# Turning the score columns so that all rows of one score lie together, and sending sixteen rows per transfer

## The chip, the cores and the metric

The kernel runs on one core of a Trainium2 chip. The metric is the device time of one execution in microseconds. Before the change three runs took 732.06, 734.3 and 736.8 us; the median is 734.3 us.

## What is computed

The input is `x` of 128 batches, each 128 nodes by 128 features, and a 128 x 128 adjacency matrix `adj` that all batches share. Two blocks are added onto `x`, one after the other, each fed with a layer norm of the running `x` followed by a maximum with 0.

```python
h = jnp.maximum(_layernorm(x), 0.0)
x = x + L0(h)      # two graph layers, then LSTMs over windows of 1, 2, 3 and 4 nodes
h = jnp.maximum(_layernorm(x), 0.0)
x = x + L1(h)      # graph attention
# L0: h = relu(adj @ (h @ Wg0 + bg0)); h = relu(adj @ (h @ Wg1 + bg1));
#     for p in 1..4: the last hidden state of an LSTM over each window of p nodes
#     is written to the last node of that window
# L1: Wh = h @ W;  s1 = Wh @ a1;  s2 = Wh @ a2
#     e[b,i,j] = leaky_relu(s1[b,i] + s2[b,j]), -inf where adj[i,j] == 0
#     out = softmax_j(e) @ Wh
```

The change concerns how the attention gets `s1` and `s2`, two numbers per node and batch, from columns (a node per partition) into rows that can be spread over all 128 partitions.

## The kernel before, in words

**Streams and groups.** The 128 batches are cut into 16 groups of eight. Stream A has eight groups and stream B has eight (`ROUNDS`), and the two are half a round apart. The order of all work is written out: the tables `START`, `LOOP` and `END` list the items of each stream, and the strings of letters A and B merge them into one list, `PROGRAM`. Every engine walks this one list in order and does its own part of each item (`pe_item`, `act_item`, `dve_item`, `pool_item`, `sp_item`). Nothing is reordered at run time, so an instruction that waits holds up all that stands behind it on its engine. The engines meet through semaphores.

**Items of a group.** `load.0` and `res.0` are loads of the same rows of `x` on SyncE's queue: one into `x_norm` (for the first norm) and one into `x_res` (for the sum). `n.*` is the first norm: statistics on VectorE (L688, L695), the reciprocal root on GpSimd (L914 to L919; in the first and last round L909), scaling on ScalarE (L606). `U`, `H`, `M`, `R` are the graph layers. `g`, `q`, `o`, `x` are the gate products of ten LSTM steps on TensorE (L513, L514, L525 for the window's inputs, L538, L539, L546 for the hidden state), `f`, `i`, `c`, `t`, `w`, `h`, `l` the elementwise parts; `h` and `l` write the high and low halves of the hidden state (`t_hi`, `t_lo`) that L538 and its neighbours multiply. `T` adds the block's result onto `x_res` and gives `xm`, `m.*` is the second norm, `V` and `W` make `WhX`. The product L475 belongs to `H`.

**The attention scores.** `WhX` holds 131 words for each of the eight batches of a group: `s1`, `s2`, the 128 columns of `Wh`, and a 1. In the first seven rounds the scores are spread out by way of memory. This is the piece that the change touches:

- `turn.0` on VectorE (L808): the first four words of each batch, 8 x 4 = 32 columns, are transposed in blocks of 32 x 32 into `turned`. Each block of 32 partitions (a `QUARTER`) of `turned` then holds 32 rows of 32 nodes. With the batch as the outer index, row `4 b + n` is word `n` of batch `b`; `n` is 0 for `s1` and 1 for `s2`, and 2 and 3 are not used.
- `rows.0` on SyncE's queue (`spread_rows`): first the prefill of `prob` (the buffer `hn`) with the transposed mask (L959), then, when the turn is done, the prefill of `others` (the buffer `hT`) with the mask (L962). Then eight transfers from L966, one for each score and quarter, write eight rows of 32 nodes each into `score_rows` in memory. Each adds 16 to `rows_out`, so a group adds 128.
- `mask.0` and `mask.2` on GpSimd (L934): when `rows_out` has 128 more for the group and the prefill has landed, the rows are read back, spread over 128 partitions and added onto the prefilled buffers. `mask.0` (into `hT`) brings `s2` and `mask.2` (into `hn`) brings `s1`.
- `top`, `turn.1`, `tops.0` find the largest score per row and spread it in the same way (L806 turns, L973 sends four transfers of eight rows, L975 reads them back). `leaky`, `sub`, `exp` and `out` finish the attention, and `store.0` writes the group (L951).

**The queue of SyncE.** All issues stand in the order of `PROGRAM` too. Around a spread of stream B this is: L959, L962, the eight issues of L966, the store of stream A's last group (L951, waits for `xo_a`), the load `x_norm_a` of a coming group (L940, waits until the norm before has read the buffer), and the load `x_res_a` (L946). Around a spread of stream A nothing follows for some 20 us.

**The queue of GpSimd.** Around stream A's spread it holds `mask.0` of A, a piece of A's first norm, `mask.2` of A, a piece of B's second norm (`neg_mean_b` first), and another of A's first norm.

Of the kernel before, what the change touches and what calls it, by code (L numbers as in the profile page):

```python
# [11 lines left out]
P = 128  # L12
# [6 lines left out]
GB = 8  # L19
# [5 lines left out]
QUARTER = 32  # L25
# [15 lines left out]
S1, S2 = 0, 1  # L41
# [94 lines left out]
def split(item):  # L136
    kind, _, number = item.partition(".")
    return kind, int(number) if number else 0
# [71 lines left out]
def build(nc, x, early, bg1, late, lstm, out, score_rows):  # L210
    ctx = ExitStack()
    with ctx:
# [41 lines left out]
        for s in range(STREAMS):  # L254
            S = Stream()
            S.s = s
            c = "ab"[s]
# [118 lines left out]
        def by_batch(ap, b=GB):  # L376
            return ap.rearrange("p (b c) -> p b c", b=b)
# [11 lines left out]
        def tile(ap, step):  # L389

            n = width_of(step)
            if STEPS[step][2] is not None:
                return ap[:, 0:n]
            return ap[:, 0:n].rearrange("p (a w c) -> p a w c", c=RUN, a=GB // RUN)
# [23 lines left out]
        def wait_emptied(eng, S, block):  # L418
            eng.wait_ge(S.emptied[block.engine], block.emptying)
# [296 lines left out]
        def dve_item(dve, S, g, item):  # L716
            kind, k = split(item)

            def block(name):
                return S.block[name, split(name)[1], g]  # L720
# [8 lines left out]
            elif kind == "H":  # L729

                b = block(item)
# [6 lines left out]
            elif kind == "M":  # L738
                b = block(item)
# [6 lines left out]
            elif kind == "r":  # L746
                b = block(f"R.{k}")
# [5 lines left out]
            elif kind == "T":  # L753
                b = block(item)
# [28 lines left out]
            elif kind in ("w", "h", "l"):  # L783
                gate = S.gate[scratch(k)]
                final = STEPS[k][1] == STEPS[k][0] - 1
                o, t = tile(gate[:, O, :], k), tile(gate[:, G, :], k)
# [14 lines left out]
            elif kind == "turn":  # L801

                wait_emptied(dve, S, S.block["W.2", 2, g])
                if k == 1:
                    dve.wait_ge(S.top_ready, 2 * g + 2)
                    nc.vector.transpose(S.turned[:, :], S.top[:, :]).then_inc(S.turned_tops, 1)  # L806
                    return
                nc.vector.transpose(S.turned[:, :], S.WhX[:, :, 0:QUARTER // GB]).then_inc(S.turned_ready, 1)  # L808
            elif kind == "add":
                s = by_batch(half(S.prob, k), BB)  # L810
                first = S.WhX[:, k * BB:(k + 1) * BB, S1:S1 + 1].to_broadcast([P, BB, P])
                if not spreads(g):
                    b = block(f"S.{k}")
# [9 lines left out]
            elif kind == "top":  # L823
                s = half(S.others if spreads(g) else S.prob, k)
                c = slice(k * BB, (k + 1) * BB)
# [24 lines left out]
            elif kind == "out":  # L850
                b = block(item)
# [7 lines left out]
                for n in range(lo, hi):  # L859
                    c = slice(n * P, (n + 1) * P)  # L860
# [43 lines left out]
        def pool_norm(pool, N, g, piece):  # L904
            if piece in (6, 7) and at_edge(g):
                h = piece - 6
                c = slice(h * BB, (h + 1) * BB)
                pool.wait_ge(N.var_ready, 2 * g + h + 1)
                nc.gpsimd.tensor_tensor(N.rstd[:, c], N.var[:, c], neg_half[:, c], ALU.pow).then_inc(N.rstd_ready, 1)  # L909
            elif piece in (6, 7):  # L910
                h = piece - 6
                c = slice(h * BB, (h + 1) * BB)
                pool.wait_ge(N.moments_ready, 2 * g + h + 1)
                nc.gpsimd.tensor_scalar(N.neg_mean[:, c], N.mv[:, c, 0], -1.0, None, ALU.mult)  # L914
                nc.gpsimd.tensor_scalar(N.var[:, c], N.mv[:, c, 1], EPS, None, ALU.add).then_inc(N.var_ready, 1)
                pool.wait_ge(N.var_ready, 2 * g + h + 1)
                nc.gpsimd.tensor_tensor(N.rstd[:, c], N.var[:, c], neg_half[:, c], ALU.pow).then_inc(N.rstd_ready, 1)
                pool.wait_ge(N.rstd_ready, 2 * g + h + 1)
                nc.gpsimd.tensor_tensor(N.shift[:, c], N.neg_mean[:, c], N.rstd[:, c], ALU.mult)\  # L919
                    .then_inc(N.shift_ready, 1)  # L920

        def pool_item(pool, S, g, item):
            kind, k = split(item)
            if kind == "n":
                pool_norm(pool, S.norm[0], g, k)
            elif kind == "m":
                pool_norm(pool, S.norm[1], g, k)
            elif kind == "mask" and k in (0, 2):

                pool.wait_ge(S.rows_out, (g + 1) * 128)  # L930
                rows, score, prefilled, came = ((S.others, S2, S.others_masked, S.others_in) if k == 0 else
                                                (S.prob, S1, S.masked, S.rows_in))
                pool.wait_ge(prefilled, (g + 1) * 16)
                nc.gpsimd.dma_start(rows[:, :], score_rows[S.s, score].rearrange("b t -> (b t)").unsqueeze(0)  # L934
                                    .to_broadcast([P, COLS]), accum_op=ALU.add).then_inc(came, 16)
# [17 lines left out]
        def spread_rows(sp, S, g):  # L953

            to, there = score_rows[S.s], S.rows_out
            if g == 0:
                sp.wait_ge(mask_ready, 3)
            wait_emptied(sp, S, S.block["V.1", 1, g])
            sp.dma_start(by_batch(S.prob[:, :]), maskT[:, :].unsqueeze(1).to_broadcast([P, GB, P]))\  # L959
                .then_inc(S.masked, 16)  # L960
            sp.wait_ge(S.turned_ready, g + 1)
            sp.dma_start(by_batch(S.others[:, :]), mask[:, :].unsqueeze(1).to_broadcast([P, GB, P]))\  # L962
                .then_inc(S.others_masked, 16)
            for n in (S1, S2):
                for r in range(0, P, QUARTER):
                    sp.dma_start(to[n, :, r:r + QUARTER], S.turned[r + n:r + QUARTER:QUARTER // GB, :])\  # L966
                        .then_inc(there, 16)

        def spread_tops(sp, S, g):
            to, there = score_rows[S.s, 2], S.tops_out  # L970
# [7 lines left out]
        def sp_item(sp, S, g, item):  # L978
            if item == "rows.0":
                spread_rows(sp, S, g)  # L980
            elif item == "tops.0":
                spread_tops(sp, S, g)
            if item == "load.0" and g < ROUNDS:
                load_norm(sp, S, g)
            elif item == "res.0":
                load_res(sp, S, g)
            elif item == "store.0" and g < ROUNDS - 1:
                store(sp, S, g)
            elif item == "store.0":
                for lo, hi in TRIPLES:  # L990
                    store(sp, S, g, lo, hi)
# [26 lines left out]
        @block.gpsimd  # L1018
        def _(pool):
            pool.memset(ones[:, :], 1.0).then_inc(fills, 1)  # L1020
            pool.memset(neg_half[:, :], -0.5).then_inc(fills, 1)
            pool.memset(ident[:, :], 0.0).then_inc(fills, 1)
            for S in (A, B):
                pool.memset(S.WhX[:, :, ONE:WX], 1.0).then_inc(fills, 1)
            for S in (A, B):
                pool.memset(S.top[:, :], 0.0).then_inc(fills, 1)
            pool.wait_ge(fills, FILLS)
            pool.affine_select(out=ident[:, :], in_=ident[:, :], compare_op=ALU.not_equal, fill=1.0, base=0,
                               pattern=[[-1, P]], channel_multiplier=1).then_inc(diag_ready, 1)
            walk(pool, pool_item)  # L1030
# [9 lines left out]
        @block.vector  # L1040
        def _(dve):
            walk(dve, dve_item)
# [50 lines left out]
```

## Time and profile before

| what | value |
|---|---|
| median of three runs | 734.3 us |
| the profiled execution | 734.34 us |
| its span | 732.5 us |
| TensorE busy | 711.8 us, 97% |
| VectorE busy | 647.8 us, 88% |
| ScalarE busy | 596.1 us, 81% |
| GpSimd busy | 140.9 us, 19% |
| score-row transfers (L966) | 112, 1.0 KB each |

The span runs from the first to the last instruction that the profiler recorded; the execution's own time has 1.8 us around it. The profile names the engines PE (TensorE), DVE (VectorE), ACT (ScalarE), POOL (GpSimd) and SP (SyncE); a `q` behind the name is the engine's queue, and PEld is the load of weights. The busy time of TensorE includes modelled ends of its products. A group of instructions is given as line, engine, operation and output<-inputs. In a timeline the first column is the start, the second how long the instruction or the merged group lasted, and the brackets hold the idle time of the engine before it and what ended it. The rows of a steady period are taken from the middle of the run, where one round of both streams takes about 87 us.

### The profile page before, as it was taken

Reading aid. Unit: us, or ns where it says so; the run is one execution under the profiler, and the core shown is the slowest. Engines: PE = TensorE matmul, PEld = TensorE weight load, DVE = VectorE, ACT = ScalarE, POOL = GpSimd, SP = SyncE. Lnnn points to the kernel's source line nnn. Section 1 sums busy time; section 2 is a strip of 40 time slices with the busy share of each in tenths; the row PEclk is TensorE's granted clock in tenths of the full one; section 3 lists DMA queues with packets and bytes.
Section 4 is the critical chain, followed back from the end, with each engine's and each line's share of the span. In section 5 each row is a group of like instructions: output and inputs, shape, how many; then the busy total and the mean of one; then the engine's idle time right before and its main releaser. Section 6 shows DMA issues by size and latency. Waiting matters only on the chain.

```text
span 732.5 us, 13986 instructions
## 1 busy us (share of the span) xinstructions
PE 711.8 (97%) x4674; PEld 641.3 (88%) x4674; DVE 647.8 (88%) x1908; ACT 596.1 (81%) x1345; POOL 140.9 (19%) x248
## 2 busy tenths in 40 slices
PE   7999999999999999999999999999999999999986
PEld 4888989998988989799898899899998898988975
DVE  4978888999888999889899898899988899878998
ACT  4876886978969699696988969798896978987754
POOL 2102011123140420404112141211313021020020
PEclk9999999999999999999999999999999999999999
DMA  8110104213543233614444234622355323365212
GB/s 253 47 30 1 54 5 115 62 57 62 168 120 84 64 91 109 144 58 89 115 113 110 68 60 128 160 59 59 59 163 132 81 62 70 102 153 108 59 30 59
DMA packets 88967, 65.26 MB, mean 89 GB/s; under 512 B 4800, under 2 KB 83008, under 8 KB 88896
## 3 DMA queue, kind: packets, MB, share of 16 engines
q1 hardware_dynamic: 84432, 49.20, 23.7%
q0 software_dynamic: 4032, 14.68, 10.9%
q8 instruction: 38, 0.62, 0.4%
q10 hardware_dynamic: 432, 0.48, 0.3%
q14 instruction: 33, 0.27, 0.1%
HBM read 41.11 MB, written 8.56 MB: 68 GB/s over the span
## 4 chain that ended last, share of the span: by engine, by line
PE 40%; DVE 23%; ACT 16%; SPq 8%; DMA 6%; issue 4%; POOL 3%; DVEq 0%; POOLq 0%
SPq L966 7%; ACT gates_a L637 4%; PE ps_a L513 4%; PE ps_a L525 4%; DMA x_norm_a<-in_x 4%; PE ps_a L514 4%; ACT hn_b L606 3%; ACT gates_b L637 3%; PE ps_b L513 3%; PE ps_b L525 3%; PE ps_b L514 3%; PE ps_b L538 2%; PE ps_b L452 2%; PE ps_b L539 2%; PE ps_b L546 2%
## 5 line engine op out<-in xcount | busy, mean ns | idle before, releaser
L637 ACT ACTIVATE gates_a<-ps_a,bias 128x256 f32<-128x256 f32 (+2 forms) x312 | 156.9, 564 | 34.3 <-PE ps_a L546 25.6
L637 ACT ACTIVATE gates_b<-ps_b,bias 128x256 f32<-128x256 f32 (+2 forms) x312 | 158.4, 564 | 26.1 <-PE ps_b L546 23.0
L513 PE MATMUL ps_a<-h_hi_a,W_hi 128*128 128x256 f32 (+2 forms) x312 | 106.9, 356 | 0.1
L513 PE MATMUL ps_b<-h_hi_b,W_hi 128*128 128x256 f32 (+2 forms) x312 | 104.5, 347 | 1.2 <-DVE xo_b L861 0.6
L514 PE MATMUL ps_b<-h_hi_b,W_lo 128*128 128x256 f32 (+2 forms) x312 | 99.0, 329 | 0.0
L514 PE MATMUL ps_a<-h_hi_a,W_lo 128*128 128x256 f32 (+2 forms) x312 | 98.4, 328 | 0.0
L525 PE MATMUL ps_b<-h_lo_b,W_hi 128*128 128x256 f32 (+2 forms) x312 | 73.1, 330 | 0.0
L525 PE MATMUL ps_a<-h_lo_a,W_hi 128*128 128x256 f32 (+2 forms) x312 | 72.9, 329 | 0.0
L538 PE MATMUL ps_b<-t_hi_b,W_hi 128*128 128x256 f32 (+2 forms) x192 | 64.4, 341 | 4.8 <-DVE t_hi_b L797 4.8
L513 PEld LDWEIGHTS ps_b<-h_hi_b,W_hi 128*128 128x128 f32 x312 | 58.9, 189 | 8.4 <-DVE h_lo_b L749 1.2
L513 PEld LDWEIGHTS ps_a<-h_hi_a,W_hi 128*128 128x128 f32 x312 | 58.9, 189 | 7.9 <-issue 2.1
L538 PE MATMUL ps_a<-t_hi_a,W_hi 128*128 128x256 f32 (+2 forms) x192 | 63.4, 337 | 1.5 <-DVE t_hi_a L797 1.5
L514 PEld LDWEIGHTS ps_a<-h_hi_a,W_lo 128*128 128x128 f32 x312 | 59.0, 189 | 6.6 <-issue 3.1
L514 PEld LDWEIGHTS ps_b<-h_hi_b,W_lo 128*128 128x128 f32 x312 | 59.0, 189 | 4.1 <-issue 0.5
L643 ACT ACTIVATE gates_b<-cell_b 128x512 f32<-128x512 f32 (+2 forms) x88 | 45.7, 519 | 16.9 <-DVE cell_b L781 11.3
L539 PE MATMUL ps_b<-t_hi_b,W_lo 128*128 128x256 f32 (+2 forms) x192 | 58.7, 312 | 0.0
L539 PE MATMUL ps_a<-t_hi_a,W_lo 128*128 128x256 f32 (+2 forms) x192 | 58.4, 311 | 0.0
L525 PEld LDWEIGHTS ps_b<-h_lo_b,W_hi 128*128 128x128 f32 x312 | 51.1, 188 | 5.0 <-DVE h_lo_b L749 0.3
L525 PEld LDWEIGHTS ps_a<-h_lo_a,W_hi 128*128 128x128 f32 x312 | 51.0, 189 | 4.8 <-DVE h_lo_a L800 0.2
L643 ACT ACTIVATE gates_a<-cell_a 128x512 f32<-128x512 f32 (+2 forms) x88 | 45.5, 517 | 8.5 <-DVE cell_a L781 7.3
L546 PE MATMUL ps_a<-t_lo_a,W_hi 128*128 128x256 f32 (+2 forms) x192 | 52.3, 313 | 0.0
L546 PE MATMUL ps_b<-t_lo_b,W_hi 128*128 128x256 f32 (+2 forms) x192 | 52.1, 312 | 0.0
(179 smaller groups left out, 1792.9 us busy)
## 6 DMA issues: line engine op xcount, KB each, us to landing
x_res_b<-in_x SPq DMA_DIRECT2D x8, 512.0 KB, 7.3
x_res_a<-in_x SPq DMA_DIRECT2D x8, 512.0 KB, 6.4
x_norm_b<-in_x SPq DMA_DIRECT2D x7, 512.0 KB, 5.9
x_norm_a<-in_x SPq DMA_DIRECT2D x7, 512.0 KB, 5.3
hn_b<-maskT SPq DMA_DIRECT2D x7, 512.0 KB, 3.6
hT_b<-mask SPq DMA_DIRECT2D x7, 512.0 KB, 3.6
hT_b<-score_rows POOLq DMA_DIRECT2D x7, 512.0 KB, 7.1
hn_b<-score_rows POOLq DMA_DIRECT2D x7, 512.0 KB, 5.3
```

What stands on the lines that cost most here:

```text
L452: last = mm(S.ps[b.bank][:, n * P:(n + 1) * P], lhs[:, c:c + P], rhs, start=(n == 0), stop=True, skip_group_check=True)
L513: mm(ps, W_hi[:, p - 1, 0, c], x_hi, start=True, stop=False)
L514: mm(ps, W_lo[:, p - 1, 0, c], x_hi, start=False, stop=False)
L525: last = mm(ps, W_hi[:, p - 1, 0, c], x_lo, start=False, stop=(at == 0))
L538: mm(ps, W_hi[:, p - 1, 1, c], h_hi, start=False, stop=False)
L539: mm(ps, W_lo[:, p - 1, 1, c], h_hi, start=False, stop=False)
L546: mm(ps, W_hi[:, p - 1, 1, c], h_lo, start=False, stop=True).then_inc(S.filled, 1)
L606: last = nc.scalar.activation(N.y[:, c], N.x[:, c], ACT.Relu, bias=N.shift[:, b:b + 1], scale=N.rstd[:, b:b + 1])
L637: nc.scalar.activation(S.gate[scratch(k)][:, gate, 0:w], S.ps[b.bank][:, 0:w], ACT.Tanh, bias=bias[:, c:c + 1], scale=1.0 if gate == G els ...
L643: nc.scalar.activation(S.gate[scratch(k)][:, G, 0:w], S.cell[scratch(k)][:, 0:w], ACT.Tanh, scale=0.5)\
L966: sp.dma_start(to[n, :, r:r + QUARTER], S.turned[r + n:r + QUARTER:QUARTER // GB, :])\
```

## The change

The transposition reads its 32 columns with the word as the outer index and the batch as the inner one. Row `8 n + b` of each quarter of `turned` is then word `n` of batch `b`, so rows 0 to 7 are `s1` of the eight batches and rows 8 to 15 are `s2`. One transfer for each quarter takes all sixteen: `score_rows[S.s, 0:2]`, with score and batch merged into one index of 16 rows, is the destination. Four transfers go per group where there were eight, and the wait of GpSimd for them counts 64 for a group in place of 128. The bytes, the destination addresses and the order of all items are as before.

```diff
@@ dve_item, turn.0
-                nc.vector.transpose(S.turned[:, :], S.WhX[:, :, 0:QUARTER // GB]).then_inc(S.turned_ready, 1)
+                nc.vector.transpose(S.turned[:, :], S.WhX[:, :, 0:QUARTER // GB].rearrange("p b c -> p c b"))\
+                    .then_inc(S.turned_ready, 1)
@@ pool_item, mask.0 and mask.2
-                pool.wait_ge(S.rows_out, (g + 1) * 128)
+                pool.wait_ge(S.rows_out, (g + 1) * 64)
@@ spread_rows
-            for n in (S1, S2):
-                for r in range(0, P, QUARTER):
-                    sp.dma_start(to[n, :, r:r + QUARTER], S.turned[r + n:r + QUARTER:QUARTER // GB, :])\
-                        .then_inc(there, 16)
+            scores = score_rows[S.s, 0:2].rearrange("n b t -> (n b) t")
+            for r in range(0, P, QUARTER):
+                sp.dma_start(scores[:, r:r + QUARTER], S.turned[r:r + 2 * GB, :]).then_inc(there, 16)
```

## Rows read from the trace of the kernel before

**Rows 1.** Busy time of one period: stretch, TensorE, its weight loads, VectorE, ScalarE, GpSimd.

```profile
292.00:379.00 87.00, 85.30 (x574) 78.02 (x573) 77.82 (x230) 73.59 (x170) 19.92 (x36) 1.00 0.40 98
```

**Rows 2.** Waits, whole run: engine and line, releaser, us in total, times, longest.

```profile
DVE stats_a L688 <- DMA x_norm_a<-in_x: 9.1, 5, 2.6
...
ACT hn_b L606 <- POOL shift_b L919: 14.3, 7, 2.7
...
PE ps_b L538 <- DVE t_hi_b L797: 4.8, 5, 1.7
```

**Rows 3.** Timeline of VectorE and ScalarE, 288 to 300 us.

```profile
288.07 0.61 DVE L861 SCALAR_TENSOR_TENSOR xo_a<-ps_a,rsum_a,xm_a 128x128 f32<-128x128 f32 x2
...
289.52 1.64 ACT L606 ACTIVATE hn_a<-x_norm_a,shift_a,rstd_a 128x128 f32<-128x128 f32 x4
...
296.52 0.48 ACT L643 ACTIVATE gates_b<-cell_b 128x336 f32<-128x336 f32 x1 [0.85 <-DVE cell_b L781]
...
299.05 0.49 DVE L688 BATCH_NORM_STATS2 stats_a<-x_norm_a 128x6 f32<-128x128 f32 x2 [2.56 <-DMA x_norm_a<-in_x]
...
299.98 0.33 DVE L797 CAST t_hi_b<-gates_b 128x336 fp32r<-128x336 f32 x1
```

**Rows 4.** Timeline of SyncE's queue, the same stretch.

```profile
286.29 6.49 SPq L966 DMA_DIRECT2D score_rows<-turned_b  x8
292.83 0.44 SPq L951 DMA_DIRECT2D out_x<-xo_a  x1
293.31 0.58 SPq L940 DMA_DIRECT2D x_norm_a<-in_x  x1
```

**Rows 5.** Single lines: shortest/median/longest in ns, first and last start.

```profile
L966 SPq DMA_DIRECT2D score_rows<-turned_b x56: 604/605/1624, 115.1 to 640.2; - x56
...
L973 SPq DMA_DIRECT2D score_rows<-turned_b x28: 286/295/317, 135.9 to 654.4; - x28
...
L808 DVE STREAM_TRANSPOSE turned_b<-WhX_b x7: 202/205/207, 114.2 to 634.2; 128x32 f32<-128x32 f32 x7
```

**Rows 6.** Timeline of TensorE, an undisturbed place and the late one.

```profile
242.57 1.02 PE L475 MATMUL ps_b<-U_b,early_sb 128*128 128x512 f32 x2
243.03 0.71 PE L513 MATMUL ps_a<-h_hi_a,W_hi 128*128 128x336 f32 x1
243.58 0.32 PE L514 MATMUL ps_a<-h_hi_a,W_lo 128*128 128x336 f32 x1
...
297.64 1.02 PE L475 MATMUL ps_a<-U_a,early_sb 128*128 128x512 f32 x2
...
300.62 0.32 PE L539 MATMUL ps_b<-t_hi_b,W_lo 128*128 128x336 f32 x1
```

**Rows 7.** Timelines of ScalarE and SyncE's queue, the first period with this wait.

```profile
202.25 1.63 ACT L606 ACTIVATE hn_a<-x_norm_a,shift_a,rstd_a 128x128 f32<-128x128 f32 x4
...
205.33 0.58 SPq L940 DMA_DIRECT2D x_norm_a<-in_x  x1
```

**Rows 8.** Timelines of GpSimd and VectorE, a spread of stream A.

```profile
250.72 0.93 POOL L934 DMA_DIRECT2D hT_a<-score_rows  x1 [8.30 <-DMA score_rows<-turned_a]
...
253.88 0.37 DVE L695 BATCH_NORM_AGGREGATE mv_b<-stats_b 128x2 f32<-128x6 f32 x4
...
254.97 0.23 POOL L914 TENSOR_SCALAR neg_mean_b<-mv_b 128x4 f32<-128x4 f32 x1
```

**Rows 9.** Timelines of four engines, the last spread of stream B.

```profile
640.79 0.38 DVE L695 BATCH_NORM_AGGREGATE mv_a<-stats_a 128x2 f32<-128x6 f32 x4
...
642.17 0.94 POOL L934 DMA_DIRECT2D hT_b<-score_rows  x1 [18.20 <-DMA score_rows<-turned_b]
643.19 0.23 POOL L914 TENSOR_SCALAR neg_mean_a<-mv_a 128x4 f32<-128x4 f32 x1
...
645.15 1.65 ACT L606 ACTIVATE hn_a<-xm_a,shift_a,rstd_a 128x128 f32<-128x128 f32 x4 [2.10 <-POOL shift_a L919]
...
646.85 0.65 PE L460 MATMUL ps_a<-ident,hn_a 128*128 128x128 f32 x4 [0.69 <-ACT hn_a L606]
```

**Rows 10.** DMA issues of the whole run: output<-input, count, size, median us to landing.

```profile
hT_a<-mask SPq DMA_DIRECT2D x7, 512.0 KB, 3.5
```

## The prediction

> **What bounds the kernel now.** I read the busy time by stretch first. In a steady period TensorE is busy for 85.30 of 87.00 us at full granted clock [rows 1], so a change elsewhere can only pay where it removes one of TensorE's few late starts. The list of waits is read next, TensorE's own before any other: the one that repeats is `ps_b L538` behind the cast `t_hi_b` of VectorE, 4.8 us in 5 places [rows 2]. The same list has VectorE waiting in 5 places, 9.1 us in all, for the load of `x_norm_a` [rows 2]. The timelines join the two. VectorE sits idle for 2.56 us ahead of `stats_a`, and the cast that TensorE wants is two instructions behind it [rows 3]. TensorE then starts `L538` with 1.7 us of idle, the longest of the five [rows 2].
>
> Why is the load late? The queue of SyncE shows it. It spends 6.49 us on the eight score-row transfers of stream B, then issues the store of `xo_a` and only then the load, at 293.31 [rows 4]. Nothing else held that load. `xo_a` was whole at 288.07 + 0.61 = 288.68, and the buffer `x_norm_a` was read for the last time at 289.52 + 1.64 = 291.16 [rows 3]. So L966 is on the path that sets the end, and it is there as issue time, not as bytes: one transfer carries eight rows of 128 bytes.
>
> **Part 1, the issues.** Eight transfers go per group, 14 groups, at 605 ns each [rows 5], and four come. The price of a sixteen-row transfer isn't in the trace. Two rows lie round it: 295 ns for `L973`, eight rows from neighbouring partitions, and 605 ns for `L966`, eight rows from every fourth partition [rows 5]. The new transfer reads neighbouring partitions, so I take about 0.3 us and keep 0.6 us. Single issues take longer today, up to 1624 ns, and with the gaps between them 8 x 0.605 = 4.8 us becomes 6.49 us; I leave 0.5 us of that in. The burst becomes 4 x 0.33 + 0.5, about 1.8 us, with a far end of 4 x 0.65 + 0.5 = 3.1 us. Either way it ends by 289.4, before the reader of `x_norm_a` is done at 291.16. The unknown price therefore does not enter the next step.
>
> **Part 2, the load of x_norm_a (5 periods).** With the queue free, the load goes out when ScalarE has read the old rows, at about 291.2 and not 293.31: 2.1 us sooner. A new wait of SyncE for ScalarE takes the place of the issue time. Behind it in the queue stands only the load of `x_res_a`, which also moves forward. Today the data come 299.05 - 293.31 = 5.74 us after the issue; kept as it is, they come at 296.95, and VectorE, idle since 299.05 - 2.56 = 296.49, loses 0.45 us. The other two things its next instructions need are there: the tanh of ScalarE ends at 296.52 + 0.48 = 297.00 [rows 3]. From the start of `stats_a` to the end of the cast it takes 299.98 + 0.33 - 299.05 = 1.26 us, so the cast is done at 298.2. TensorE would be free for it at 297.64 + 0.46 = 298.10, after the pair of L475 [rows 6]. It loses 0.15 us. This is the hardest of the five. The first has the load at 205.33 and its reader done at 202.25 + 1.63 = 203.88 [rows 7], 1.45 us to win; the four others wait (9.1 - 2.56) / 4 = 1.6 us on average.
>
> The worth of it is more than the idle time in the list. Undisturbed, the second matmul behind the pair of L475 starts 243.58 - 242.57 = 1.01 us after the pair; here it takes 300.62 - 297.64 = 2.98 us [rows 6]. That is 1.97 us lost for 1.7 us of idle, 0.27 us more for each. Five places give 4.8 + 5 x 0.27 = 6.15 us; less 0.15, **6.0 us**. If the load were no sooner on VectorE at all, this would be 0; if all is hidden, 6.15.
>
> **Part 3, the rows of stream A (7 groups).** GpSimd waits at the accumulating transfer `hT_a` for the rows, and four further pieces and `hn_a` are queued behind it before `neg_mean_b`. At 250.72 the rows let it go; `neg_mean_b` starts at 254.97 although its input `mv_b` was there at 253.88 + 0.37 = 254.25 [rows 8]. Rows that come some 3 us sooner win the 0.72 us of the difference, and no more, since `mv_b` is then the last to come. ScalarE waits for the result in 7 places, 14.3 us in all [rows 2], which becomes about 14.3 - 7 x 0.72 = 9.3. TensorE's list has no large wait behind these activations, so I take **0** for the time, and 5.0 us as the upper end.
>
> **Part 4, the rows of stream B in the last round.** GpSimd starts `hT_b` at 642.17; behind it is the norm of stream A, whose `mv_a` was ready at 640.79 + 0.38 = 641.17. It could follow at 641.2, not 643.19, which is 1.9 us of ScalarE's wait of 2.10 us and TensorE's idle of 0.69 us [rows 9]. With a restart like the one above I take **0.9 us**, between 0 and 1.9. The prefill that this transfer also waits for lands 3.5 us after its issue [rows 10], about when the earlier rows do. In the other periods stream B's rows lead a GpSimd that is busy with norms anyway, so nothing comes of them there.
>
> **Part 5, the turn.** The transposition writes as many elements as before, 202 to 207 ns [rows 5]; only the order in which its input is walked changes, a jump of 131 words at each element instead of at each fourth. I take 0; it cannot gain, since the element count is the same, and the upper price is in the last rival.
>
> **The sum** is 6.0 + 0 + 0.9 = 6.9 us. The profiled execution took 734.34 us (732.5 us of span and 1.8 us round it), and 734.34 - 6.9 = **727.4 us**. The median of the runs is 734.3 us, so it makes no difference which is taken.
>
> **Rivals.** (a) *ScalarE's earlier start counts too.* TensorE drains its banks through ScalarE, and some of the 5.0 us of part 3, and all 1.9 us of part 4, could arrive: 734.3 - 6.15 - 5.0 - 1.9 = 721.3 at the far end, and 734.3 - 6.15 - 2.5 - 1.9 = 723.8 with half of part 3. For it: ScalarE idles next to those places. Against: TensorE's row in the waits names VectorE, not ScalarE. Chance 0.17.
>
> (b) *The wait moves.* The load, sent sooner, could land later after its issue because store, load and residual load overlap in another way; if 1.3 us is lost there in each period, five times 1.3 is 6.5 us of VectorE's 9.1 and hardly more than 3 us of the gain is left: 731. Against: the store has 2.5 us of lead over the load (288.7 to 291.2), where it had 0.48 us. Chance 0.13.
>
> (c) *Nothing moves.* Issue time may follow the rows, 16 rows at twice 605 ns, four of which are as long as eight now; or the change does not shorten the queue for another reason. Then 734.3. The row against it is `L973`, 295 ns at the same size as `L966`. The Trainium skill speaks for this outcome: "DMA: Bandwidth & Descriptors", section "Issuing engines are not separate DMA queues", holds that the sequencer's time to initiate a DMA is usually small beside the DMA itself, by which halving the number of issues gives 734.3. Here the trace disagrees: 6.49 us of initiating stand ahead of a load whose data take 5.74 us. Chance 0.10.
>
> (d) *Slower.* The turn is the one instruction whose work per element changes. VectorE does it 14 times, directly ahead of copies that TensorE needs. If the wider jumps cost 0.5 us more each, 14 x 0.5 = 7.0 us eat the gain, and from there on it is slower; at 1.0 us more the time is 734.3 - 6.9 + 14.0 = 741.4. Against: the old order already jumps at every fourth element and takes 0.2 us for 32. Chance 0.06.
>
> The forecast itself has 0.54, and its own range is 725 to 729.5. **Range:** 723.5 (about half of rival a) to 732.5, which takes in rival b and leaves out c, d and the far part of a. About 1% (7.3 us) is what a measurement of this kernel can tell from no change, and 727.0 is that bound, just beside my forecast. Faster by over 1%: all of (a) and 0.23 of the 0.54, so 0.40. Within 1%: the other 0.31, (b) and (c), 0.54. Slower: 0.06.
>
> **What the profile after will show.** `L966` 28 times for each stream at 0.3 us (0.6 if the sixteen rows cost as the spread eight do), a burst of 1.5 to 3.1 us. SyncE waiting at L940 for ScalarE's `hn_a L606`. VectorE's wait for `x_norm_a` below 1 us in all, TensorE's `L538` below 0.5 us. GpSimd's waits for the rows of A some 3 us shorter each; ScalarE's for `shift_b` near 9.3 us. `L808` at 0.2 us. The prediction is wrong if the load of `x_norm_a` still reaches VectorE late, or if TensorE, freed at L538, stops somewhere else in the same period.

## The result, and the profile after

The changed kernel takes **724.48 us** (median of four runs, 723.42 to 724.87) against 733.72 us for the kernel before on the same chip (732.06 to 736.8). The ratio is 0.9888, 95% interval 0.9862 to 0.9914: faster by 9.2 us, where the prediction said 6.9 (727.4 us, range 723.5 to 732.5). The measured time lies inside that range and 0.5 us below the narrower 725 to 729.5 us that the forecast itself had. The same code built again gave 0.9879 (0.9855 to 0.9903).

The busy time by stretch is read first, as [rows 1] was for the kernel before: stretch, TensorE, its weight loads, VectorE, ScalarE, GpSimd, granted clock.

```profile
205.00:291.00 86.00, 86.00 (x583) 79.23 (x582) 79.08 (x235) 74.58 (x171) 20.23 (x36) 1.00 0.41 99
291.00:377.00 86.00, 86.00 (x582) 79.25 (x581) 79.07 (x238) 74.29 (x172) 20.54 (x36) 1.00 0.40 99
```

TensorE no longer has a gap in a steady period: 86.00 of 86.00 us at full granted clock, where it had 85.30 of 87.00. The chain of waits says the same from the other end. In the kernel before its engine line was the first below, with L966 as its largest single line; after the change it is the second.

```profile
PE 40%; DVE 23%; ACT 16%; SPq 8%; DMA 6%; issue 4%; POOL 3%; DVEq 0%; POOLq 0%
```

```profile
PE 90%; DVE 6%; ACT 2%; DMA 1%; issue 1%; SPq 0%; DVEq 0%
```

SyncE's queue after the change, the lines that answer to [rows 4] (start, duration, instruction):

```profile
284.38 2.96 SPq L967 DMA_DIRECT2D score_rows<-turned_b  x4
287.39 0.41 SPq L952 DMA_DIRECT2D out_x<-xo_a  x1
289.31 0.39 SPq L941 DMA_DIRECT2D x_norm_a<-in_x  x1
```

ScalarE and VectorE over the same stretch, the lines that answer to [rows 3]:

```profile
287.64 1.64 ACT L606 ACTIVATE hn_a<-x_norm_a,shift_a,rstd_a 128x128 f32<-128x128 f32 x4
...
294.14 0.47 DVE L781 SCALAR_TENSOR_TENSOR cell_b<-gates_b 128x336 f32<-128x336 f32 x1
294.53 0.47 DVE L688 BATCH_NORM_STATS2 stats_a<-x_norm_a 128x6 f32<-128x128 f32 x2
295.23 0.51 DVE L793 SCALAR_TENSOR_TENSOR gates_b<-gates_b 128x336 f32<-128x336 f32 x1 [0.22 <-ACT gates_b L643]
295.77 0.34 DVE L797 CAST t_hi_b<-gates_b 128x336 fp32r<-128x336 f32 x1
```

The burst lasts 2.96 us where it lasted 6.49, and SyncE is done with the store at 287.80. It then waits for ScalarE, which has read the old rows at 287.64 + 1.64 = 289.28; the load goes out at 289.31. `stats_a` follows its neighbour with no idle, where 2.56 us stood [rows 3]. TensorE, against [rows 6]:

```profile
295.75 1.02 PE L475 MATMUL ps_a<-U_a,early_sb 128*128 128x512 f32 x2
296.21 0.72 PE L538 MATMUL ps_b<-t_hi_b,W_hi 128*128 128x336 f32 x1
296.76 0.32 PE L539 MATMUL ps_b<-t_hi_b,W_lo 128*128 128x336 f32 x1
```

The second matmul behind the pair starts 296.76 - 295.75 = 1.01 us after it, the undisturbed pitch, where it was 2.98 us. The waits of the whole run have neither of the two rows of [rows 2] that named VectorE and TensorE (`stats_a`, `ps_b L538`); GpSimd's and ScalarE's are shorter:

```profile
POOL hT_a L935 <- DMA score_rows<-turned_a: 47.4, 7, 16.0
...
ACT hn_b L606 <- POOL shift_b L920: 13.0, 7, 1.9
```

**Where the 10.2 us between the two spans are.** I took the starts of B's first and last burst of score rows as marks. The profiled executions spent (before, after) 115.1 and 115.2 us ahead of the first, 520.0 and 512.0 us between the two, and 97.3 and 95.1 us from the start of the last to the end. Then I laid the matmuls of the two traces side by side, in their order, and noted where the distance grows:

| place (time in the trace before) | what it is | us won |
|---|---|---|
| 199 to 225, 280 to 305, 383 to 395, 460 to 500, 556 to 600 | L538 behind the load of `x_norm_a` | 0.93, 2.10, 0.89, 1.46, 1.65: 7.0 |
| 160 to 175, 258 to 265 | behind two of A's bursts, those longer than 6 us | 0.38, 0.66: 1.0 |
| 646 to 653 | behind B's last burst | 1.5 |
| 703 to 706 | TensorE's clock fell in the trace before, not in the one after | 0.8 |

The sum is 10.3, and 0.1 of it went in the stretch ahead of the first burst. The last row is no effect of the change. It is the stretch 704 to 708 us of the kernel before, with a granted clock of 0.61, where the change and the kernel with B's last burst alone have 1.00 at the same products; the changed kernel run once more has the same fall at these products (0.50 from 696.5 to 699.5 us), so it comes in some executions of either kernel. Without it the spans are 9.4 us apart; the times are 9.2 us apart.

```profile
704.00:708.00 4.00, 3.41 (x17) 3.21 (x16) 3.28 (x13) 1.53 (x4) 1.09 (x1) 0.61 0.02 4
```

### The profile page after: what moved, and what is told of

Read it like the earlier page. It is cut to its first block, busy times and chain, and to the rows that moved or that the text cites. A ratio compares the mean times of both kernels' runs of the same rounds, so it can differ in the third digit from the quotient of the medians.

```text
span 722.3 us, 13930 instructions
## 1 busy us (share of the span) xinstructions
PE 705.0 (98%) x4674; PEld 639.7 (89%) x4674; DVE 648.3 (90%) x1908; ACT 596.6 (83%) x1345; POOL 144.3 (20%) x248
## 4 chain that ended last, share of the span: by engine, by line
PE 90%; DVE 6%; ACT 2%; DMA 1%; issue 1%; SPq 0%; DVEq 0%
PE ps_b L513 7%; PE ps_b L525 7%; PE ps_b L514 7%; PE ps_a L525 7%; PE ps_a L513 7%; PE ps_a L514 7%; PE ps_a L452 4%; PE ps_b L452 4%; PE ps_b L538 4%; PE ps_a L538 4%; PE ps_b L539 4%; PE ps_b L546 4%; PE ps_a L546 4%; PE ps_a L539 4%; PE ps_a L485 2%; PE ps_b L485 2%
## 5 line engine op out<-in xcount | busy, mean ns | idle before, releaser
L637 ACT ACTIVATE gates_a<-ps_a,bias 128x256 f32<-128x256 f32 (+2 forms) x312 | 157.3, 565 | 33.1 <-PE ps_a L546 24.3
L513 PE MATMUL ps_a<-h_hi_a,W_hi 128*128 128x256 f32 (+2 forms) x312 | 106.7, 355 | 0.0
L513 PE MATMUL ps_b<-h_hi_b,W_hi 128*128 128x256 f32 (+2 forms) x312 | 104.2, 346 | 1.1 <-DVE xo_b L862 0.5
L538 PE MATMUL ps_b<-t_hi_b,W_hi 128*128 128x256 f32 (+2 forms) x192 | 65.8, 349 | 0.0
L513 PEld LDWEIGHTS ps_a<-h_hi_a,W_hi 128*128 128x128 f32 x312 | 58.9, 189 | 7.2 <-issue 2.1
L513 PEld LDWEIGHTS ps_b<-h_hi_b,W_hi 128*128 128x128 f32 x312 | 58.9, 189 | 6.9 <-ACT gates_b L637 0.9
L538 PE MATMUL ps_a<-t_hi_a,W_hi 128*128 128x256 f32 (+2 forms) x192 | 63.3, 336 | 1.5 <-DVE t_hi_a L797 1.5
L539 PE MATMUL ps_b<-t_hi_b,W_lo 128*128 128x256 f32 (+2 forms) x192 | 58.7, 312 | 0.0
L539 PE MATMUL ps_a<-t_hi_a,W_lo 128*128 128x256 f32 (+2 forms) x192 | 58.4, 310 | 0.0
L915 POOL TENSOR_SCALAR neg_mean_b<-mv_b 128x4 f32<-128x4 f32 x24 | 7.6, 318 | 233.5 <-DVE mv_b L695 233.5
## 6 DMA issues: line engine op xcount, KB each, us to landing
x_res_b<-in_x SPq DMA_DIRECT2D x8, 512.0 KB, 7.4
x_res_a<-in_x SPq DMA_DIRECT2D x8, 512.0 KB, 5.6
x_norm_b<-in_x SPq DMA_DIRECT2D x7, 512.0 KB, 6.3
x_norm_a<-in_x SPq DMA_DIRECT2D x7, 512.0 KB, 4.2
hn_b<-maskT SPq DMA_DIRECT2D x7, 512.0 KB, 3.5
hT_b<-mask SPq DMA_DIRECT2D x7, 512.0 KB, 3.7
hT_b<-score_rows POOLq DMA_DIRECT2D x7, 512.0 KB, 5.3
hn_b<-score_rows POOLq DMA_DIRECT2D x7, 512.0 KB, 5.1
```

Source lines behind the costliest of these rows:

```text
L513: mm(ps, W_hi[:, p - 1, 0, c], x_hi, start=True, stop=False)
L538: mm(ps, W_hi[:, p - 1, 1, c], h_hi, start=False, stop=False)
L539: mm(ps, W_lo[:, p - 1, 1, c], h_hi, start=False, stop=False)
L637: nc.scalar.activation(S.gate[scratch(k)][:, gate, 0:w], S.ps[b.bank][:, 0:w], ACT.Tanh, bias=bias[:, c:c + 1], scale=1.0 if gate == G els ...
```

## The experiments

In all of them the median is set beside the kernel before on the same chip.

**The change once more, B alone, A alone, and the old count of transfers with the new turn** (kernel before: 734.12 us). The first is the changed kernel, unaltered.

> The changed kernel, unaltered, as the yardstick on this chip. By every theory 724 to 725 us against 733 to 734 for the kernel before, with TensorE's five late starts at L538 gone.

B alone, made from the kernel before:

```diff
+                if S.s == 1:
+                    columns = columns.rearrange("p b c -> p c b")
...
+            if S.s == 1:
+                scores = score_rows[S.s, 0:2].rearrange("n b t -> (n b) t")
+                for r in range(0, P, QUARTER):
+                    sp.dma_start(scores[:, r:r + QUARTER], S.turned[r:r + 2 * GB, :]).then_inc(there, 16)
+                return
```

> Stream B turned and sent in the new way, stream A in the old way. Theory 1 (the gain comes from SyncE's queue: stream B's burst no longer stands ahead of the load of x_norm_a): the five late starts at L538 are gone, 6.1 us, the last round keeps its part, and only what the rows of A bring is missing: 725 to 726.5 us. Theory 2 (the gain comes from the rows reaching GpSimd sooner, where only stream A's GpSimd waits in steady rounds): 731 to 733 us.

A alone has `S.s == 0` in the same places:

> Stream A in the new way, stream B in the old way. Theory 1: VectorE still waits 9 us for x_norm_a and TensorE 4.8 us at L538; 732 to 733.5 us, the rows of A being worth 1 to 2 us. Theory 2: 725 to 727 us.

The new turn with eight transfers of eight neighbouring rows, shown against the change (GpSimd waits for 128 a group again):

```diff
-            scores = score_rows[S.s, 0:2].rearrange("n b t -> (n b) t")
-            for r in range(0, P, QUARTER):
-                sp.dma_start(scores[:, r:r + QUARTER], S.turned[r:r + 2 * GB, :]).then_inc(there, 16)
+            for n in (S1, S2):
+                for r in range(0, P, QUARTER):
+                    sp.dma_start(to[n, :, r:r + QUARTER], S.turned[r + n * GB:r + (n + 1) * GB, :]).then_inc(there, 16)
```

> The new turn, but eight transfers of eight neighbouring rows per group instead of four of sixteen. If the step between the partitions sets the issue price (295 ns at L973, 605 ns at the old L966), each costs 0.3 us, a burst 2.9 to 3.4 us, which still ends before ScalarE has read x_norm_a: 724 to 725.5 us, no worse than the change. If the number of transfers sets it, each costs 0.6 us, the burst is 5.7 to 6.5 us as before, and the time is 733 us.

| kernel | median, us | ratio | interval |
|---|---|---|---|
| the change once more | 723.58 | 0.9879 | 0.9855 to 0.9903 |
| B alone | 723.76 | 0.9881 | 0.9857 to 0.9905 |
| A alone | 730.38 | 0.9956 | 0.9939 to 0.9972 |
| eight neighbouring rows | 724.19 | 0.9877 | 0.9854 to 0.9901 |

B's bursts bring it all; with them changed, A's add nothing that the times can tell. A alone gave 3.7 us, more than expected, and its waits show why: they are the two of [rows 2] again, but half as long.

```profile
DVE stats_a L688 <- DMA x_norm_a<-in_x: 6.6, 5, 1.6
...
PE ps_b L538 <- DVE t_hi_b L797: 2.4, 5, 0.7
```

Its seven B bursts, unchanged in code, all take 5.64 to 5.70 us. In the kernel before, three of the five that stand ahead of a late load took longer (6.49, 6.23, 6.03), each by a single long issue or gap. Lined up matmul by matmul, 2.6 us of what A alone wins lie at L538 in just these three places, and nothing at the other two; another 1.0 us lies behind A's own first two bursts.

Why those bursts were shorter stays open. The traffic of the DMA queues offers one candidate, a packet of the instruction queue (queue, kind: packets, MB, share of the 16 engines). In the kernel before it is there in the burst of 6.49 us (286.2 to 292.8 us, first two lines) and not in one of 5.68 us (374 to 379.8 us, third line). But the trace of A alone has it too in the burst at the same place (286.2 to 292.1 us, last line), and that burst took 5.69 us:

```profile
q1 hardware_dynamic: 1145, 0.53, 29.5%
q8 instruction: 1, 0.02, 1.2%
...
q1 hardware_dynamic: 1152, 0.53, 32.9%
...
q8 instruction: 1, 0.02, 1.3%
```

So such a packet stands in the burst with the long issue, and also in bursts without one. The long bursts may be chance of the single execution; a part of the 3.7 us of A alone would then be chance as well, which no run here settles.

The fourth kernel settles what a transfer costs to issue. Single issues, shortest/median/longest in ns, of the eight neighbouring rows and then of the change's sixteen:

```profile
L967 SPq DMA_DIRECT2D score_rows<-turned_b x56: 263/297/2273, 115.2 to 630.8; - x56
```

```profile
L967 SPq DMA_DIRECT2D score_rows<-turned_b x28: 312/662/1492, 115.2 to 629.5; - x28
```

Eight rows from neighbouring partitions take 297 ns (median), half of the 605 ns that eight rows from every fourth partition took [rows 5]. So halving the number of transfers was not needed: the turned order alone brings the burst to 3.5 to 4.7 us and the time to the same place. The median of 662 ns for sixteen rows misleads: nearly every burst has two dear issues at its head (0.66 and 1.04 us) and then two of 0.42. The eight neighbouring rows have three dear ones (0.56, 0.54 and 0.63 us), and the old burst had two as well (0.68 and 1.08 us, then six of 0.605).

**More rows per transfer** (kernel before: 732.57 us).

```diff
-            scores = score_rows[S.s, 0:2].rearrange("n b t -> (n b) t")
+            scores = score_rows[S.s, 0:4].rearrange("n b t -> (n b) t")
...
-                sp.dma_start(scores[:, r:r + QUARTER], S.turned[r:r + 2 * GB, :]).then_inc(there, 16)
+                sp.dma_start(scores[:, r:r + QUARTER], S.turned[r:r + 4 * GB, :]).then_inc(there, 16)
```

> The change with all 32 rows of each quarter sent in one transfer (the sixteen unused words go to spare rows in memory), still four per group. It measures the issue price by rows: 295 ns for eight rows (L973) and 420 ns for sixteen (the undisturbed issues of the change) give 670 ns for 32 if the price grows with the rows, 420 ns if it doesn't. In both cases the burst stays under 4 us and the time at 724 to 725.5 us.

723.0 us, ratio 0.9866 (0.9848 to 0.9883), B's bursts 2.68 to 3.19 us. Shortest and median issue are those of the sixteen rows; beyond sixteen the price does not follow the rows:

```profile
L967 SPq DMA_DIRECT2D score_rows<-turned_b x28: 312/662/1090, 114.2 to 628.4; - x28
```

**The queue made longer again** (kernel before: 732.57 us for the first three, 732.7 for the last). The four transfers are sent again, the copies to rows of memory that nobody reads. `TIMES` stands for the number, GpSimd waits for all copies, and twice means both streams.

```diff
-            scores = score_rows[S.s, 0:2].rearrange("n b t -> (n b) t")
+            for again in range(TIMES):
+                at = 0 if again == 0 else 1 + 2 * again
+                scores = score_rows[S.s, at:at + 2].rearrange("n b t -> (n b) t")
...
```

> The change with each of the four transfers of both streams sent a second time to spare rows in memory, eight issues of sixteen rows; GpSimd waits for all of them. Theory 1 has a threshold: the burst grows by about 1.85 us to some 4.7 us and still ends about when ScalarE has read x_norm_a (289.3 us in the changed kernel's second period, burst from 284.4), so nothing or little is lost: 724.5 to 726 us. If each us of queue time costs in proportion, half of the gain is gone: 729 us.

> The change with stream B's four transfers sent three times, twelve issues; stream A as in the change. The burst is about 6.5 us, as long as before the change though nothing else of it is undone. Theory 1: the load of x_norm_a goes out as late as before, VectorE waits for it again, TensorE loses some 6 to 7 us at L538: 730 to 732 us. If the gain came from the turn, the transfer count or the earlier rows of A: 724.5 to 726 us.

> As the run with stream B's transfers sent three times, but four times, sixteen issues, a burst of some 8.4 us. Theory 1: beyond the threshold each us of queue time ahead of the load costs a us in each of five periods, so 5 x 1.85 = 9 us more than that run: 739 to 742 us. If TensorE had another slack to take it up: under 735 us.

> The change with stream A's four transfers sent three times (the extra ones to spare rows) and stream B's once: A's burst is some 6.4 us, as before the change, with nothing behind it in SyncE's queue for 20 us. It puts the price on the rows of A reaching GpSimd 3.7 us later, part 3 of the prediction: none by the prediction, 723.5 to 724.5 us; up to 5 us if ScalarE's later start counts, 727 to 729 us.

| kernel | B's bursts, us | median, us | ratio | interval |
|---|---|---|---|---|
| both twice | 4.5 to 5.5 | 729.0 | 0.9945 | 0.993 to 0.9961 |
| B three times | 6.4 to 7.5 | 741.66 | 1.0133 | 1.0106 to 1.0161 |
| B four times | 8.2 to 9.3 | 762.26 | 1.0391 | 1.037 to 1.0413 |
| A three times | 2.7 to 3.1 | 732.72 | 1.0009 | 0.9993 to 1.0024 |

With both twice the wait that the change removed is back, because the load goes out right behind the store again (VectorE and TensorE in the waits, then SyncE's queue):

```profile
DVE stats_a L688 <- DMA x_norm_a<-in_x: 5.3, 5, 1.5
...
PE ps_b L538 <- DVE t_hi_b L797: 1.6, 4, 0.7
```

```profile
286.61 5.49 SPq L969 DMA_DIRECT2D score_rows<-turned_b  x8
292.14 0.42 SPq L952 DMA_DIRECT2D out_x<-xo_a  x1
292.61 0.58 SPq L941 DMA_DIRECT2D x_norm_a<-in_x  x1
```

My 724.5 to 726 was a miss, and 729 was the figure I had set beside it for a cost in proportion to the burst. The trace does not bear that reading out. The one burst of 4.53 us ahead of a late load, at 373 us, costs nothing, lined up with the change; the four of 5.4 to 5.5 us cost 0.7 to 1.1 us each. I had the burst at 4.7 us and four of five were longer. Three and four times B go on in the same direction, 15.8 and 24.3 us of `stats_a`, 11.6 and 20.0 us of L538, but the times rise by far more than the 730 to 732 and 739 to 742 us that I had expected. The trace of B four times shows why, in the stretches around one of the five late loads (stretch, TensorE busy, weight loads, VectorE, ScalarE, GpSimd, granted clock), and in TensorE's own timeline:

```profile
396.00:400.00 4.00, 1.10 (x5) 0.27 (x3) 0.03 (x1) 0.98 (x3) 1.07 (x2) 0.90 0.94 218
400.00:404.00 4.00, 2.71 (x10) 2.71 (x11) 3.63 (x10) 0.91 (x2) 0.00 (x0) 0.50 0.72 183
404.00:406.00 2.00, 2.00 (x11) 2.00 (x11) 1.48 (x7) 0.69 (x3) 1.30 (x3) 0.50 0.00 1
406.00:410.00 4.00, 4.00 (x30) 3.72 (x30) 3.14 (x7) 2.91 (x6) 1.87 (x3) 1.00 0.27 32
```

```profile
401.29 0.65 PE L538 MATMUL ps_b<-t_hi_b,W_hi 128*128 128x336 f32 x1 [4.19 <-DVE t_hi_b L797]
401.74 0.48 PE L539 MATMUL ps_b<-t_hi_b,W_lo 128*128 128x336 f32 x1
```

During the 4.19 us of idle the granted clock falls to 0.50, that is 1.2 of 2.4 GHz, and stays there until 406; L539 takes 0.48 us where it takes 0.32. The late load is paid for twice. The clock fell in all five of these places, during idles of 3.2 to 4.6 us; in B three times it fell 0.7 us behind the idle of 3.1 us in the first of the five, and not behind the 3.2 us in the fifth. With up to 1.7 us of idle, as in the kernel before [rows 2], it stayed whole in that period [rows 1].

A three times was the second miss: I expected nothing and it cost the whole gain. Its waits and one period of it:

```profile
POOL hT_a L935 <- DMA score_rows<-turned_a: 74.9, 7, 19.5
...
ACT hn_b L606 <- POOL shift_b L920: 21.7, 7, 4.2
...
PE ps_b L513 <- ACT h_hi_b L627: 5.0, 4, 1.6
```

```profile
381.00:470.00 89.00, 87.37 (x580) 79.88 (x579) 78.83 (x233) 74.13 (x171) 20.49 (x36) 0.98 0.38 96
...
351.00:355.00 4.00, 4.00 (x16) 3.51 (x17) 3.62 (x12) 3.45 (x8) 0.00 (x0) 0.57 0.00 0
```

Here too the clock is part of the price. TensorE waits for `h_hi_b` in four places; behind the two of 1.5 and 1.6 us the clock fell to 0.50 for 3.4 us (the last line is the first of them, the other is at 440 us), though it had stayed whole behind the 1.7 us of the kernel before. So the length of the idle alone does not tell whether it falls; what else does stays open. Lined up with the kernel before, these two places lose 3.4 and 3.5 us, and three of the four others 0.7 to 1.1 us each. Each fall lasts 3.4 us at half clock; half of that, 1.7 us in each of the two places, is an estimate of what the clock took.

In the steady rounds A's bursts took 6.4 to 7.6 us here, no more than 2 us above the 5.7 us that most of them take in B alone, where those cost nothing. So A's rows have slack down to about the old burst and hardly any behind it, and the kernel before stands right on that edge. Ahead of the last round two of its bursts of A were longer than 6 us, 6.09 at 156.05 and 6.16 at 243.22, and these are the two places of the table. At the second the kernels with a burst of 5.7 us or less (the change, A alone, B alone) win 0.66 us and those with 6.1 or more (the load from ScalarE, the store behind the load) nothing. At the first the change, A alone and the store behind the load (5.68 us there) win some 0.4 us, and B alone, with 6.08 us, nothing. No wait of TensorE is listed there. TensorE from L513 to the first product of stream A, in the kernel before and in B alone:

```profile
259.39 0.47 PE L513 MATMUL ps_b<-h_hi_b,W_hi 128*128 128x512 f32 x1
...
262.85 0.32 PE L513 MATMUL ps_a<-h_hi_a,W_hi 128*128 128x256 f32 x1
```

```profile
257.13 0.47 PE L513 MATMUL ps_b<-h_hi_b,W_hi 128*128 128x512 f32 x1
...
260.01 0.28 PE L513 MATMUL ps_a<-h_hi_a,W_hi 128*128 128x256 f32 x1
```

3.46 against 2.88 us for the same products: the late start of `hn_b` [rows 8] reaches TensorE here.

**The load alone** (both on the kernel before, with all eight strided transfers; kernel before: 732.7 us). In the first, ScalarE issues the load itself, right behind its last read of the buffer. In the second, A's store goes behind the load.

```diff
+        LATER = range(3, ROUNDS)
...
+            if item == "n.9" and S is A and g + 1 in LATER:
+                act_norm(act, S, S.norm[0], g, k)
+                act.wait_ge(S.norm[0].done, (g + 1) * 2)
+                act.dma_start(by_batch(S.norm[0].x[:, :]), x_v[:, group(S, g + 1), :]).then_inc(S.x_norm_in, 16)
+                return
...
-            if item == "load.0" and g < ROUNDS:
+            if item == "load.0" and g < ROUNDS and not (S is A and g in LATER):
```

> The kernel before, with its eight strided transfers, but stream A's later loads of x_norm (groups 3 to 7, the five that VectorE waited for) are issued by ScalarE right after it has read the old rows, so stream B's burst no longer stands ahead of them. Rows, turn and GpSimd's waits are untouched. Theory 1: VectorE's 9.1 us and TensorE's 4.8 us at L538 go, 6 us of the time, less what five issues cost ScalarE: 726.5 to 729 us. If the gain of the change came from the rows, the turn or fewer issues as such: 732 to 735 us.

```diff
+            elif item == "store.0" and S is A and g < ROUNDS - 2:
+                held_back.append((S, g))
...
+                for held in [h for h in held_back if h[0] is S]:
+                    held_back.remove(held)
+                    store(sp, *held)
```

> The kernel before, but stream A's store is issued behind the load of x_norm_a instead of 0.5 us ahead of it. The load goes out 0.5 us sooner and, without a 512 KB store just ahead of it, should land some 4.2 us after its issue as in the changed kernel and not 5.3 to 5.7 us, so the data are 1.5 to 1.9 us sooner against waits of 1.3 to 2.6 us. If that reading is right, most of the gain of the changed kernel comes back with all eight transfers in place: 727.5 to 730 us. If the load's time to landing does not depend on the store, 0.5 us in five places: 731 to 733 us.

726.63 us, ratio 0.9928 (0.9907 to 0.9948), and 727.81 us, 0.9941 (0.992 to 0.9963). SyncE's queue and the load on ScalarE's in the first:

```profile
286.09 6.42 SPq L973 DMA_DIRECT2D score_rows<-turned_b  x8
...
290.98 0.38 ACTq L617 DMA_DIRECT2D x_norm_a<-in_x  x1
```

The burst is as long as it was, 6.42 us, and the load passes it. Its waits have no `stats_a` behind the load and no `ps_b L540` of TensorE (the old L538), and 6.1 us are won (3.8 to 6.8 by the interval): this is Part 2 of the prediction by itself. In the second the load still goes out as late as 292.34, and 4.9 us are won. Two things add up: it goes out 1.0 us sooner than in the kernel before, 0.5 us of it for the store and the rest for a burst that took 5.67 us in this trace, and it lands 4.5 us (median) after its issue with the store behind it, against 5.3 us with the store just ahead:

```profile
292.34 0.44 SPq L940 DMA_DIRECT2D x_norm_a<-in_x  x1
292.83 0.58 SPq L951 DMA_DIRECT2D out_x<-xo_a  x1
```

**B's last burst alone** (kernel before: 733.08 us).

```diff
+                if S.s == 1 and g == 6:
+                    cols = cols.rearrange("p b c -> p c b")
...
+            if S.s == 1 and g == 6:
+                scores = score_rows[S.s, 0:2].rearrange("n b t -> (n b) t")
+                for r in range(0, P, QUARTER):
+                    sp.dma_start(scores[:, r:r + QUARTER], S.turned[r:r + 2 * GB, :]).then_inc(there, 16)
```

> The kernel before with the turn and the four transfers of sixteen rows in one place only: the last spread of stream B (group 6). All the other spreads are as before. In the two traces the stretch from the start of B's last burst to the end of the span is 97.35 us before (635.15 to 732.5) and 95.11 us with the change (627.19 to 722.3), 2.2 us less, where the prediction's Part 4 had 0.9. Theory 1: this whole 2.2 us comes from the last burst alone, by way of hT_b on GpSimd and the norm of stream A behind it. Then the stretch is 95.0 to 95.5 us and the time 2.2 us below the kernel before, ratio 0.997. Theory 2: the last burst gives the 0.9 us of Part 4 and the rest of the 2.2 us is left over from the periods before it (stream A's last rows, the last tops). Then the stretch is 96.2 to 96.6 us, ratio 0.999. Theory 3: the last burst gives nothing. Then 97.2 to 97.5 us, ratio 1.000. The interval of the times is some 0.2% wide, so the stretch in the trace tells more than the ratio. In every case VectorE still waits 5 times for x_norm_a, about 9 us, and TensorE 5 times at L538.

730.78 us, ratio 0.9976 (0.9962 to 0.9991): 2.3 us, with an interval from 0.7 to 2.8. SyncE and GpSimd there, against [rows 9]:

```profile
633.74 2.69 SPq L970 DMA_DIRECT2D score_rows<-turned_b  x4
...
637.70 0.95 POOL L937 DMA_DIRECT2D hT_b<-score_rows  x1 [15.17 <-DMA score_rows<-turned_b]
639.86 0.39 POOL L917 TENSOR_SCALAR neg_mean_a<-mv_a 128x4 f32<-128x4 f32 x1 [1.21 <-DVE mv_a L695]
```

The stretch from the burst to the end is 95.1 us, as with the whole change. GpSimd now waits 1.21 us for VectorE instead of the other way round. Matmul by matmul, 1.45 us are won behind the burst in this kernel, in the change and in B alone, and nothing in the three that keep the old burst there. The remaining 0.75 us up to the 2.2 us between 97.3 and 95.1 is the clock in the trace before. So the premise of all three theories, 2.2 us to be shared out, held 0.75 us too much; the last burst gives all that is left.

## Why the prediction was right, and what it sized wrong

The mechanism is the one forecast: L966 was on the path as issue time ahead of one load, in five places, and the load alone brings 6.1 of the 9.2 us. The rest is in terms that I had sized too small. The gain of 1.1% (ratio 0.9888, interval from 0.9 to 1.4%) fell into "faster by over 1%", which I had given 0.40, less than the 0.54 for a change within 1%.

- **Part 1**, the price of an issue: 0.42 us, between 0.3 and 0.6 as bounded, plus two dear ones at the head of each burst. I had read the length of the old burst beyond 8 x 0.605 us as gaps and single long issues; 0.55 us of it are the same two at its head, in every burst. The new burst is 2.7 to 3.1 us, near the far end (3.1) and not near my 1.8. As predicted it made no difference: the load waits for its reader.
- **Part 2**, 6.0 us: the experiment on ScalarE's queue measures 6.1 us; lined up matmul by matmul the five places hold 7.0, in that kernel as in the change. What I undersized is the restart behind each idle: 0.27 us in the prediction, and (7.0 - 4.8) / 5 = 0.45 us lined up. The 0.15 us left over at the hardest place (0.11 by its own rows) was not lost, since the data came in 4.2 us (first line below, after; second, before; medians) and not in the 5.7 us I had kept:

```profile
x_norm_a<-in_x SPq DMA_DIRECT2D x7, 512.0 KB, 4.2
```

```profile
x_norm_a<-in_x SPq DMA_DIRECT2D x7, 512.0 KB, 5.3
```

- **Part 3**, 0 us: it measured 1.0 us, in two of seven places, and here the reasoning failed. "TensorE's list has no large wait behind these activations" was true and not enough: ScalarE's late start passed 0.66 and 0.38 us on to TensorE without a row of idle. I had read the hand-over at GpSimd right in the place I looked at [rows 8], which is one of those two, and spread it over all seven: `hn_b` now waits 13.0 us in all and not 9.3.
- **Part 4**, 0.9 us: it measured 1.5 us, within its bounds. I had priced TensorE's listed idle (0.69) with one restart; the delay of ScalarE behind it (1.9) reached TensorE at three places in a row, 0.84, 0.29 and 0.34 us.
- **Part 5**, 0: right for the time. The turn itself takes 225 to 228 ns (medians; the line below is of the change) where it took 202 to 205, some 0.3 us of VectorE in all 14. B alone and A alone, each with the new turn in one stream, show no cost of it, and eight transfers with the new turn are as fast as four.

```profile
L808 DVE STREAM_TRANSPOSE turned_b<-WhX_b x7: 226/228/228, 114.3 to 626.3; 128x32 f32<-128x32 f32 x7
```

- **Rivals.** (a) was true in part: 1.0 of the 5.0 us of Part 3 and 1.5 of the 1.9 us of Part 4 arrived. (b) is refuted: the load landed 1.1 us sooner after its issue, not later. (c) is refuted by the change, by B alone and by the eight neighbouring rows, faster by 9.2 to 10.4 us. (d) is refuted. The Trainium skill says in "DMA: Bandwidth & Descriptors", section "Issuing engines are not separate DMA queues", that initiating on another engine saves only the sequencer's time and that this is usually small beside the DMA. The first half agrees with this case; the second does not, with eight transfers of 1 KB ahead of one load in a queue: 6.42 us of issuing stood ahead of a load that lands some 4.5 us after its issue, and the load moved to another engine's queue is worth 6.1 us.

The terms as measured are 7.0 + 1.0 + 1.5 = 9.5 us, against 9.2 us in the times, whose interval reaches from 6.3 to 10.1 us. None of the twelve kernels beats the change by more than the measurement can tell; with TensorE busy for all of a steady period, no more is to be had from the queue there.

## What to carry to other kernels

Look at what stands behind a burst of small transfers in its queue: a load behind 6 us of issuing can go out late, here by 1.5 to 2.1 us in five places, however few bytes the burst moves. Give the queue just enough room that the load waits for its reader again, since all beyond that is free to lose, and everything short of it is paid for, at times with the clock on top, as in all five places of B four times and in two of A three times. And lay the matmuls of two traces side by side by their starts: the idle that was listed here, 4.8 and 0.69 us, is 5.5 of the 9.5 us that came back.

## What the runs showed that I had not expected

- The price of issuing is set by how the rows lie: 297 ns for eight rows of neighbouring partitions, 605 ns for eight of every fourth, 420 ns for sixteen or thirty-two neighbouring ones, and two dear issues (0.66 and 1.04 us for sixteen rows) at the head of nearly every burst.
- A load of 512 KB lands 5.3 us after its issue with a store of the same size 0.5 us ahead of it, and 4.2 us with the store 1.9 us ahead.
- During 4.2 us of idle TensorE's granted clock fell to 0.50 and stayed there until 406 us in the trace of B four times. It also fell behind 1.5 and 1.6 us of idle in A three times, but not behind 3.2 us in the fifth place of B three times. The fourth sending of B's transfers cost 20.6 us (741.66 to 762.26), with bursts only 1.8 us longer in five places.
- The stretch before the first burst took 113.6 to 116.9 us in the profiled executions of kernels that are the same up to there. Spans of single profiles differ by that much with no cause in the change; stretches between two marks agree to some tenths.
